# A binary two-convolution block: the first take-off two products earlier, and a new plan for the passed channels

## What was changed

The first convolution's take-off is issued behind 14 products of the second convolution in place of 16; 22 products then follow it in place of 20. The work of the passed channels goes by one table over all steps: two more of them are added and stored in steps 1 to 7 (11 in place of 9), twelve in steps 8 to 27 (15 before), and 9 in steps 28 to 33 (8 before). For that, the loops of SyncE and ScalarE are written out, so every wait there is on a constant.

```diff
+FIRST = 14
-PASS_HEAD_LOADS = {c: (c + PASS_AT_START - 1,) for c in (1, 2, 3, 4)}
-PASS_LOADS = {5: (8,), 6: (9,), 7: (10,), 9: (11,), 10: (12,), 11: (13,)}
-PASS_LAST_LOADS = {5: (8, 9), 6: (10, 11), 7: (12, 13)}
-PASS_HEAD_ADDS = {1: (0, 1), 2: (2, 3), 3: (4, 5)}
-PASS_ADDS = {4: (6,), 5: (7,), 7: (8,), 8: (9,), 9: (10,), 11: (11,)}
-PASS_LAST_ADDS = {4: (6,), 5: (7,), 7: (8, 9), 8: (10, 11), 9: (12, 13)}
+PASS_LOADS = {1: (4, 5), 2: (6,), 3: (7, 8), 4: (9,), 5: (10,), 7: (11,), 8: (12,), 10: (13,), 11: (14,),
+    13: (15,), 15: (16,), 16: (17,), 18: (18,), 19: (19,), 21: (20,), 23: (21,), 24: (22,), 26: (23,),
+    27: (24,), 28: (25,), 29: (26, 27), 30: (28, 29), 31: (30, 31)}
+PASS_ADDS = {1: (0, 1), 2: (2, 3), 3: (4, 5, 6), 4: (7,), 5: (8,), 6: (9,), 7: (10,), 9: (11,), 10: (12,),
+    12: (13,), 13: (14,), 15: (15,), 17: (16,), 18: (17,), 20: (18,), 21: (19,), 23: (20,), 25: (21,),
+    26: (22,), 28: (23,), 29: (24,), 30: (25,), 31: (26, 27), 32: (28, 29), 33: (30, 31)}
...
-            for it, c in steps(sp.Fori, MAIN_SLOTS, head=MAIN_SLOTS - AHEAD, turns=3, count=IMAGES + 1):
+            it = 0
+            for c in range(IMAGES + 1):
...
-                    taps(1, before, 0, 4)
+                    products(1, before, 0, FIRST)
                 if now is not None:
                     take_off(0, now)
...
-                    taps(1, before, 4, TAPS - 4).then_inc(conv_ready[1], 1)
+                    products(1, before, FIRST, TAPS * CHUNKS).then_inc(conv_ready[1], 1)
...
-            for it, c in steps(act_engine.Fori, MAIN_SLOTS, head=4, turns=3):
+            it = 0
+            for c in range(IMAGES + 3):
```

More of the change, by code:

```diff
@@ L3 @@
 from contextlib import ExitStack
+from itertools import product
 IMAGES = 32
@@ L40 @@
 PASS_AT_START = 4
-PASS_TURN = 6
 WARM_UP = 24
@@ L106, in high_slot @@
     return c % HIGH_SLOTS, it * (MAIN_SLOTS // HIGH_SLOTS) + c // HIGH_SLOTS
-PASS_HEAD_LOADS = {c: (c + PASS_AT_START - 1,) for c in (1, 2, 3, 4)}
-PASS_LOADS = {5: (8,), 6: (9,), 7: (10,), 9: (11,), 10: (12,), 11: (13,)}
-PASS_LAST_LOADS = {5: (8, 9), 6: (10, 11), 7: (12, 13)}
-PASS_HEAD_ADDS = {1: (0, 1), 2: (2, 3), 3: (4, 5)}
-PASS_ADDS = {4: (6,), 5: (7,), 7: (8,), 8: (9,), 9: (10,), 11: (11,)}
-PASS_LAST_ADDS = {4: (6,), 5: (7,), 7: (8, 9), 8: (10, 11), 9: (12, 13)}
-def passes(it, c, head, turn, last):
-    table = turn if not isinstance(it, int) else last if it else head
-    return [(it * PASS_TURN + k, k % PASS_SLOTS, it + k // PASS_SLOTS) for k in table.get(c, ())]
+PASS_LOADS = {1: (4, 5), 2: (6,), 3: (7, 8), 4: (9,), 5: (10,), 7: (11,), 8: (12,), 10: (13,), 11: (14,),
[4 more added lines that the diff above has]
+    26: (22,), 28: (23,), 29: (24,), 30: (25,), 31: (26, 27), 32: (28, 29), 33: (30, 31)}
 def binary_block(nc, x, w1, w2, params, out):
@@ L227, in load_act, with load_pass @@
                 sp.dma_start(main[slot][:, :], src).then_inc(act_in[slot], 16)
-            def load_pass(n, slot, turn, reused=True):
-                if reused:
+            def load_pass(n):
+                slot, turn = n % PASS_SLOTS, n // PASS_SLOTS
+                if turn:
                     sp.wait_ge(pass_out[slot], turn * 16)
-                src = x[bass.ds(n, 1), P + HALF:2 * P, :].rearrange("o i (h q) -> (o i h) q", h=2)
+                src = x[n:n + 1, P + HALF:2 * P, :].rearrange("o i (h q) -> (o i h) q", h=2)
                 sp.dma_start(pass_tile[slot][:, :], src).then_inc(pass_in[slot], 16)
@@ L252, in _ @@
                 load_act(0, c, reused=False)
-                load_pass(c - 2, c - 2, 0, reused=False)
-            load_pass(PASS_AT_START - 1, PASS_AT_START - 1, 0, reused=False)
-            for it, c in steps(sp.Fori, MAIN_SLOTS, head=MAIN_SLOTS - AHEAD, turns=3, count=IMAGES + 1):
-                peeled = isinstance(it, int) and it == 0
+                load_pass(c - 2)
+            load_pass(PASS_AT_START - 1)
+            it = 0
+            for c in range(IMAGES + 1):
                 leaving = image(it, c - 1)
@@ L260, in _ @@
                     load_mix(it, c - 1)
[L261 to L265, removed]
+                for n in PASS_LOADS.get(c, ()):
+                    load_pass(n)
+                ahead = c + AHEAD_AT_START - 1 if c < MAIN_SLOTS - AHEAD else c + AHEAD
+                if image(it, ahead) is not None and c > 0 and not (c < MAIN_SLOTS - AHEAD and ahead >= MAIN_SLOTS):
+                    if ahead == MAIN_SLOTS - 1:
                         sp.wait_ge(s_signs[0], 1)
                         sp.wait_ge(s_signs[1], 1)
-                    load_act(it, ahead, reused=not peeled or ahead >= MAIN_SLOTS)
+                    load_act(it, ahead, reused=ahead >= MAIN_SLOTS)
             for s in range(HIGH_SLOTS):
@@ L449, in _, with products @@
         def _(pe):
-            def taps(k, n, first, count):
+            def products(k, n, first, stop):
                 b = buffers(k, n)[0]
-                for tap in range(first, first + count):
+                for tap, chunk in list(product(range(TAPS), range(CHUNKS)))[first:stop]:
                     kh, kw = divmod(tap, 3)
[L454 to L460, removed]
+                    at = 2 + (chunk * CHUNK_ROWS + kh) * PITCH + kw - 1
+                    window = packed[b][:, at:at + CHUNK_ROWS * PITCH].rearrange("p (r c) -> p r c", c=PITCH)
+                    ins = nc.tensor.matmul(conv[b][:, chunk * BANK:chunk * BANK + CHUNK],
+                                           signs[k][:, tap * P:(tap + 1) * P], window[:, :, 0:SIDE],
+                                           start=(tap == 0), stop=(tap == TAPS - 1))
                 return ins
@@ L490, in _ @@
                         pe.wait_ge(up_summed[0], now)
-                    taps(0, now, 0, 5)
+                    products(0, now, 0, 20)
                 if last is not None and (now is not None or before is None):
@@ L494, in _ @@
                 if now is not None:
-                    taps(0, now, 5, TAPS - 5).then_inc(conv_ready[0], 1)
+                    products(0, now, 20, TAPS * CHUNKS).then_inc(conv_ready[0], 1)
                 if before is None and now is not None:
@@ L574, in _ @@
                     round_low(0, now, reused=not isinstance(now, int) or now > 0)
-                for n, slot, turn in passes(it, c, PASS_HEAD_ADDS, PASS_ADDS, PASS_LAST_ADDS):
+                for n in PASS_ADDS.get(c, ()):
+                    slot, turn = n % PASS_SLOTS, n // PASS_SLOTS
                     act_engine.wait_ge(pass_in[slot], turn * 16 + 16)
@@ L636, in store_pass @@
                 pool.dma_start(dst, pass_tile[slot][:, :]).then_inc(pass_out[slot], 16)
[L638 to L641, removed]
             def clip_upper(n):
@@ L663, in _ @@
                     clip_upper(IMAGES - 4)
-                for n in adds.get(c, ()):
+                for n in PASS_ADDS.get(c, ()):
                     pool.wait_ge(pass_added, n + 1)
```

## The computation

```python
def bconv3x3(x, w, stride=1):
    bx = binarize(x)            # +1 where x >= 0, else -1
    bw = binarize(w)
    return conv(bx, bw, padding=1)

x_act, x_idle = (x[:, :P], x[:, P:])
out = hardtanh(bn(bconv3x3(x_act, w1), ...1) + x_act)
x_idle = x_idle + move0_bias[None, :, None, None]
out = channel_shuffle(jnp.concatenate([out, x_idle], axis=1))
x_act2, x_idle2 = (out[:, :P], out[:, P:])
out = hardtanh(bn(bconv3x3(x_act2, w2), ...2) + x_act2)
x_idle2 = x_idle2 + move1_bias[None, :, None, None]
out = channel_shuffle(jnp.concatenate([out, x_idle2], axis=1))
```

## Baseline

| what | before |
|---|---|
| median of 3 runs | 507.87 us (507.7 to 508.65) |
| profiled execution, its own time | 508.29 us |
| its span | 506.5 us |
| busy TensorE / VectorE / ScalarE / GpSimd | 461.4 / 453.3 / 417.7 / 136.4 us |
| moved by DMA | 206.83 MB, mean 408 GB/s |
| idle of TensorE before convolution products, released by `sum_up` | 17.1 us, 31 times |
| idle of VectorE before `sum_up`, released by the take-off | 17.2 us, 33 times |

### One profiled run, no edit

How to read it: one execution, slowest core, us unless ns; L and a number is a source line. 1 busy time by engine, 2 the same in 40 slices (tenths; PEclk the granted TensorE clock), 3 DMA queues, 4 the chain that set the end, 5 groups by cost and what they waited for, 6 DMA issues and landing times. The chain is left out here.

```text
span 506.5 us, 6963 instructions
## 1 busy us (share of the span) xinstructions
PE 461.4 (91%) x2628; PEld 255.2 (50%) x2628; DVE 453.3 (89%) x361; ACT 417.7 (82%) x227; POOL 136.4 (27%) x131
## 2 busy tenths in 40 slices
PE   5999989999999899999999999999999999999670
PEld 2455545555555455555555555555555555555330
DVE  4677998999999999999999999999999999999574
ACT  2676896979999888978998788978998789878963
POOL 0011222223332232233332232333332232334210
PEclk9899999999999999999999999999999999999986
DMA  7999997899999999999999999999999999999997
GB/s 305 427 364 428 426 422 325 325 428 415 423 407 429 425 422 423 395 428 416 431 413 423 426 423 420 404 427 422 432 415 424 426 422 425 412 382 393 429 426 325
DMA packets 24426, 206.83 MB, mean 408 GB/s; under 512 B 3296, under 2 KB 3296, under 8 KB 12512
## 3 DMA queue, kind: packets, MB, share of 16 engines
q1 hardware_dynamic: 12352, 103.95, 50.7%
q0 software_dynamic: 7168, 51.38, 24.2%
q10 hardware_dynamic: 4896, 51.38, 23.9%
HBM read 103.95 MB, written 102.76 MB: 408 GB/s over the span
## 5 line engine op out<-in xcount | busy, mean ns | idle before, releaser
L458 PE MATMUL conv<-packed,signs 128*128 128x392 f16 x2304 | 414.3, 335 | 27.3 <-DVE main L334 17.1
L458 PEld LDWEIGHTS conv<-packed,signs 128*128 128x128 f16 x2304 | 223.3, 98 | 207.7 <-issue 44.1
L627 POOL TENSOR_SCALAR main<-main,t 128x1568 f32<-128x1568 f32 x58 | 95.3, 1643 | 225.4 <-DVE packed L319 218.9
L530 ACT ACTIVATE low_conv<-conv 128x1568 f16<-128x1568 f32 x64 | 94.0, 1468 | 62.0 <-PE conv L458 62.0
L334 DVE SCALAR_TENSOR_TENSOR main<-conv,t,main 128x1568 f32<-128x1568 f32 x64 | 118.3, 1848 | 17.2 <-PE conv L468 17.2
L326 DVE SCALAR_TENSOR_TENSOR main<-low_conv,t,main 128x1568 f32<-128x1568 f16 x64 | 120.8, 1889 | 3.3 <-ACT low_conv L530 3.3
L568 ACT ACTIVATE high<-main,t 128x3136 f32<-128x3136 f32 x32 | 92.7, 2897 | 5.3 <-DVE main L341 5.3
L587 ACT ACTIVATE main<-main,t 128x3136 f32<-128x3136 f32 x30 | 87.0, 2900 | 2.2 <-DVE main L341 1.5
L319 DVE TENSOR_TENSOR packed<-upper,lower 128x1680 f16<-128x1680 f16 x64 | 66.2, 1034 | 11.3 <-PE conv L458 4.2
L341 DVE TENSOR_SCALAR main<-main,t 128x3136 f32<-128x3136 f32 (+1 forms) x37 | 67.5, 1824 | 1.4
L540 ACT ACTIVATE upper<-main,t 128x1624 f16<-128x1624 f32 x31 | 50.9, 1641 | 5.4 <-DMA main<-x 5.4
(11 more groups left out here) (43 smaller groups left out, 20.5 us busy)
## 6 DMA issues: line engine op xcount, KB each, us to landing
main<-x SPq DMA_DIRECT2D x31, 1568.0 KB, 15.1
out<-main ACTq DMA_DIRECT2D x30, 1568.0 KB, 11.6
pass<-x SPq DMA_DIRECT2D x32, 784.0 KB, 12.1
main<-x SPq DMA_DIRECT2D x32, 784.0 KB, 8.4
out<-high POOLq DMA_DIRECT2D x32, 784.0 KB, 8.6
out<-pass POOLq DMA_DIRECT2D x32, 784.0 KB, 12.5
out<-main ACTq DMA_DIRECT2D x4, 784.0 KB, 6.7
main<-w SPq DMA_DIRECT2D x2, 576.0 KB, 8.5
```

The source lines that it names most:

```text
L458: ins = nc.tensor.matmul(conv[b][:, chunk * BANK:chunk * BANK + CHUNK], signs[k][:, tap * P:(tap + 1) * P], window[:, :, 0:SIDE], start=(t ...
L530: nc.scalar.activation(chunk_view(low_conv[b][:, :]), bank_view(b), ACT.Copy, bias=0.0, scale=GRID / RADIX).then_inc(low_ready[k], 1)
L627: return nc.gpsimd.tensor_scalar(part, part, high[:, 1:2], low[:, 1:2], ALU.min, ALU.max)
```

## Forecast, written ahead of the run

The prediction took mutual waits of TensorE and VectorE to bound the long middle, with DMA full beside them. From 507.9 us it took 8.3 for the shorter steps and added 2.4 for costs: 502.0 us, range 498.5 to 507.5.

## Measured

Slower: a run takes 0.56% more time than it did.

The changed kernel takes 511.3 us (509.15 to 513.08, 16 runs) against 507.87 us before (507.06 to 509.47, 16 runs). The ratio is 1.0056, with a 95% interval of 1.0042 to 1.007, so it is slower by 2.8 us by the ratio and by 3.4 us by the medians. Its profiled execution has a span of 510.9 us (before: 506.5). It was one of the slowest of its kernel (512.72 us), so the two traces lie somewhat further apart, 4.4 us, than the two kernels.

A forecast was written before the change was run, and what follows sets the result against it.

The forecast's parts named there:

- slower case: Whole kernel: first steps delayed 3 us, take-off gain eaten, end waits 2 us longer; about 510 us, chance of slower 0.13.
- late mixed-in loads: In shorter steps, some landings of the mixed-in channels come late, costing 0 to 0.3 us each, 1 to 2 us in all.
- free stretch from 75 to 100 us: In the head, DMA at share 0.83 and 321 GB/s was to fit two more passed images, though loads come partly before.
- the ring: Long middle: TensorE and VectorE wait for each other; step 14.26 to about 13.95 us, 7 to 9 us in all.
- Three passed images fewer: In the middle, 1.6 MB each in and out less was to hold DMA's demand near 415 GB/s.
- One more passed image in the last steps: At the end, where VectorE waited 3.19 us for a mixed-in load, it was to cost 1 us.

## Afterwards

### Why the prediction was wrong

Forecast were 502.0 us (498.5 to 507.5) and a faster kernel; it took 511.3 us and was slower by a ratio of 1.0056. The terms: a step is the work on one image, about 14.3 us; passed images are channels that only move from input to output; the mixed-in load brings the other channels that VectorE needs before the second convolution of an image.

The main cause of the slower kernel: passed images were packed more densely into a stretch where the DMA queues were already full (a busy share of 1.01 to 1.02 at 427 GB/s), and the mixed-in load behind them comes late, with VectorE and then TensorE standing still. In the changed kernel VectorE waited 4.33 us for one such load, until 55.96 us, and the kernel is 4.0 us behind from that step to the end. The plan with the take-off left at 16 products took 511.84 us (ratio 1.0055), as slow as both together; the take-off moved alone took 505.68 us (ratio 0.995). Between the two kernels with the early take-off (1.0056 / 0.995 = 1.0107) the new plan costs about 1.1% of the time, 5.4 us. In size the other miss is the larger one: the earlier take-off was forecast to give 8.3 us and gave 2.5, while the plan was priced at 2.4 us and cost 5.4. The prediction's own slower case, about 510 us, named both: extra passed loads that delay the first steps, and late mixed-in loads that eat the take-off's gain.

- **The head's two extra images (steps 1 to 7) fit into the free stretch from 75 to 100 us.** This step failed, and it is the one that turned the sign. The prediction had seen that the loads come partly before that stretch, where DMA had a share of 1.01, and put nothing on it in the sum; it stood only in its slower case, with 3 us. It cost 4.0 us. An estimate of the size was to be had from the profile before: one passed load is 0.80 MB; at 427 GB/s it takes 1.9 us if it has DMA to itself, and SyncE's queue had 50.7% of the engines' time, so what stands behind it in that queue comes 3.7 us later. Measured were 5.1 us, of which 1.1 us was room: the mixed-in load landed 13.8 us after its issue and not 8.7. The passed load was issued at 31.87 us with another one, ahead of the mixed-in load of 42.12 us in the same queue. Within one queue of a DMA engine descriptors start in order, says the Trainium skill (DMA: Bandwidth & Descriptors, Two DMAs through the same engine are not ordered); the later landing agrees with it. Moving that load one step later took the wait away and put waits of 1.95 and 1.40 us into the next two steps; leaving the plan of steps 1 to 7 as it was and catching up in steps 8 to 12 gave four waits in a row of 0.95 to 1.59 us. The time stayed at 510 to 512 us each time. It stayed there too, at 510.81 us, when GpSimd's clip was put ahead of the passed stores: that kernel had made up the loss of step 3 by step 6, and then needed 14.43 us per step in the middle (steps 6 to 30). So the late load is what the changed kernel lost its time on, and why no kernel with the new plan that moves all images got below 510 us is shown only in part.
- **TensorE and VectorE wait for each other in a ring, and an earlier take-off shortens each step by 0.3 us.** The wait was read rightly: VectorE's wait for the take-off fell from 17.2 to 8.5 us. The 7 to 9 us of time did not come, since a second limit lay only just behind the ring: a step took 14.31 us before and 14.37 after. The 1 to 2 us that the prediction put on late mixed-in loads were too little: in steps 6 to 30 those waits grew from 2.2 to 7.0 us, and in the kernel before such a load landed only 0.2 us ahead of its use (median, 150 to 400 us). With the passed transfers left out of 18 steps, and GpSimd's clip ahead of its stores, a step took 13.91 us, close to the 13.95 us that the prediction had worked out; so the ring was priced well, and the limit behind it was not.
- **A term that was missing: the lower sum beside GpSimd's clip.** With the earlier take-off VectorE's lower sum overlaps GpSimd's clip that follows a passed store by up to 0.98 us, where 0.3 us was common before, and it takes up to 2.64 us in place of 1.84; in all, its busy time grew by 3.4 us. The Trainium skill (SBUF — State Buffer, Who interferes with whom) says that a VectorE instruction with two SBUF inputs contends with a GpSimd instruction that reads SBUF; the traces agree: the upper sum, which has one input in PSUM, took 1.85 us beside the same clip. But with the clip issued ahead of the passed store, the long sums were gone (busy time 117.9 us for 124.2), the waits for mixed-in loads were longer by 6.3 us, and the time was the same (ratio 1.0056). So this term is not the cause either.
- **Three passed images fewer keep DMA's demand in the middle in bounds.** Half right: DMA moved 410 GB/s in place of 420 there (300 to 350 us). But its busy share was still 1.00 (1.01 before), the mixed-in load landed after 8.8 us as against 8.7 (median, 150 to 400 us), and the step was no shorter. Without any passed transfers it landed after 7.8 us, and then the step was.
- **One more passed image in the last steps costs 1 us.** It did not: from the second convolution's pack in step 30 to the end it is 63.0 us before and 62.9 after, though the wait for the last mixed-in load grew from 3.19 to 4.04 us.

Left open: the written-out loops were not tried without the plan. They can't explain the loss at 55.96 us: it lies in steps that were written out before too, and the wait there goes away when one passed load is moved. And the step of the middle is the same with both (14.31 and 14.32 us with 16 products). Open is also why the middle, with three passed images fewer, needed 14.37 and 14.43 us per step in the kernels with the early take-off and the new plan.

### What to carry to other kernels

Where DMA is busy all the time, moving a transfer earlier has a price: find the load with the least room behind it in the same queue, and estimate its lateness from the bytes put ahead of it and the queue's share of the engines (here 3.7 us for a measured 5.1). A wait inside a ring of engines is worth only what the next limit leaves; before counting it for each step, measure how close the next one is, here by the 0.2 us between a load's landing and its first use. And look at what a faster engine will run beside.

### What the runs showed of the hardware that was not expected

DMA's busy share says little about room: it was 1.00 to 1.01 both at 420 and at 410 GB/s, and without the passed transfers it was still 0.94 at 352 GB/s. And an idle stretch can cost TensorE twice: behind a wait of 4.42 us its products took 339 ns each at a granted clock of 0.50, and behind one of 1.93 us 284 ns (4.54 us for 16) at 0.62. But the length of the wait alone does not decide it: with GpSimd's clip ahead of its stores TensorE idled 2.91 us in step 3, and the granted clock stayed at 1.00, with 14 products in 2.56 us.
